# Attention logits from plain f32 queries and keys in 32-row tiles of the array

**Profiler page.** The page is one execution under the profiler, slowest core; times in us unless marked ns, Lnnn a source line. Parts: engine busy times, 40 slices in busy tenths (PEclk is TensorE's granted clock), DMA queues, the critical chain, the costliest instruction groups (busy, mean ns, idle before and its releaser), DMA issues.

```text
span 220.4 us, 3769 instructions; the slowest of 8 cores (216.7 to 220.4 us)
## 1 busy us (share of the span) xinstructions
PE 183.8 (83%) x1283; PEld 144.9 (66%) x1283; DVE 138.6 (63%) x353; ACT 123.2 (56%) x341; POOL 103.1 (47%) x185
## 2 busy tenths in 40 slices
PE   0499199998676799999988699879979999999990
PEld 0499199883554577545976485434439988889980
DVE  0249945563489956445579969872687753447655
ACT  2185048767656467441499969971026576465611
POOL 5089921563889873800025544694599910000000
PEclk9999769999969679999999769997997999999996
DMA  5999980000000004065000000000000000000001
GB/s 122 256 249 255 262 353 7 3 1 1 3 0 0 0 10 136 0 207 224 1 4 0 0 0 3 0 1 3 1 0 4 0 0 0 0 3 0 0 0 50
DMA packets 3100, 11.91 MB, mean 54 GB/s; under 512 B 451, under 2 KB 1418, under 8 KB 2826
## 3 DMA queue, kind: packets, MB, share of 16 engines
q1 hardware_dynamic: 2496, 11.33, 17.3%
q10 hardware_dynamic: 586, 0.36, 0.7%
HBM read 11.41 MB, written 0.27 MB: 53 GB/s over the span
## 4 chain that ended last, share of the span: by engine, by line
PE 58%; DVE 25%; ACT 9%; issue 3%; DMA 3%; SPq 0%; DVEq 0%
PE PS L820 9%; PE PS L797 8%; PE PS L721 5%; PE PS L675 5%; PE PS L634 5%; PE PS L425 3%; DMA haar<-in_haar 3%; PE PS L737 3%; DVE key_parts L1245 3%; PE PS L395 2%; DVE key_parts L1125 2%; ACT probs L1013 2%; PE PS L496 2%; PE PS L432 2%; DVE mx L1261 2%
## 5 line engine op out<-in xcount | busy, mean ns | idle before, releaser
L1268 POOL TENSOR_TENSOR zfactor<-zfactor,half_power 128x2 f32<-128x2 f32 x18 | 13.2, 732 | 32.5 <-ACT turned L1038 32.3
L675 PE MATMUL PS<-early,probs 128*128 128x128 f32 (+1 forms) x108 | 20.7, 308 | 8.4 <-ACT probs L1013 3.6
L1328 DVE TENSOR_TENSOR qh<-hid,qa 128x370 fp32r<-128x370 f32 x24 | 14.4, 605 | 18.2 <-ACT hid L1091 14.6
L1088 ACT ACTIVATE qa<-PS,late 128x370 fp32r<-128x370 f32 x24 | 13.7, 571 | 20.4 <-PE PS L820 20.4
L675 PEld LDWEIGHTS PS<-early,probs 128*128 128x128 f32 (+1 forms) x108 | 13.7, 159 | 14.7 <-issue 11.7
L1261 DVE TENSOR_REDUCE mx<-PS 128x2 f32<-128x356 f32 x36 | 18.6, 522 | 5.8 <-PE PS L639 4.9
L634 PE MATMUL PS<-key_parts,qa 128*128 128x356 f32 x48 | 19.2, 444 | 3.2 <-DVE key_parts L1245 2.9
L797 PE MATMUL PS<-qa,key_parts 128*128 128x370 f32 x72 | 20.3, 336 | 0.1
L1023 DVE COPY turned<-PS 128x384 f32<-128x384 f32 (+1 forms) x27 | 14.4, 538 | 6.6 <-PE PS L675 6.5
L1013 ACT ACTIVATE probs<-PS,zbias,zfactor 128x178 f32<-128x178 f32 x36 | 16.8, 562 | 2.0 <-DVE zbias L1277 2.0
L1013 ACT ACTIVATE probs<-PS,mx 128x178 f32<-128x178 f32 x36 | 12.5, 412 | 8.8 <-DVE mx L1261 8.8
(11 more groups left out here) (241 smaller groups left out, 507.7 us busy)
## 6 DMA issues: line engine op xcount, KB each, us to landing
w<-in_w SPq DMA_DIRECT2D x1, 2304.0 KB, 10.9
w<-in_w SPq DMA_DIRECT2D x1, 1536.0 KB, 21.6
w<-in_w_rest SPq DMA_DIRECT2D x2, 768.0 KB, 13.6
w_qk<-in_w_qk SPq DMA_DIRECT2D x2, 576.0 KB, 16.3
rows<-in_rows SPq DMA_DIRECT2D x1, 768.0 KB, 17.0
w_pw<-in_w_pw SPq DMA_DIRECT2D x1, 720.0 KB, 16.3
pl_cols<-in_pl_cols SPq DMA_DIRECT2D x1, 576.0 KB, 9.8
pg_cols<-in_pg_cols SPq DMA_DIRECT2D x1, 576.0 KB, 12.0
```

What stands on the lines that cost most here:

```text
L675: ins = nc.tensor.transpose(PS[:, bank, 128 * c:128 * c + n], probs[0:n, u % PRING].rearrange("p j t -> p (j t)")[:, 128 * c:128 * c + 128 ...
L1088: nc.scalar.activation(hid_hi[u % 3], PS[:, H_BANKS[u % 3], 0:XN], ACT.Relu, bias=b1[:, u:u + 1])
L1328: nc.vector.tensor_tensor(hid_lo[u % 3], hid[u % 2][:], hid_hi[u % 3], ALU.subtract).then_inc(lo_ready, 1)
```

**Old kernel.**

| measure | before |
|---|---|
| time, median of 3 runs | 221.59 us (221.39 to 222.62) |
| time of the profiled execution | 222.16 us |
| its span on the slowest core | 220.4 us |
| TensorE busy | 183.8 us (83%) |
| VectorE busy | 138.6 us (63%) |
| ScalarE busy | 123.2 us (56%) |
| GpSimd busy | 103.1 us (47%) |
| mean granted TensorE clock, slowest core | 0.921 |
| first logits of attention 1 / attention 2 | 62.2 us / 112.0 us |

**Computes.**

```python
# a tokenizer makes 50 image tokens (class token + 7x7) of each image; 128 text tokens are joined
# attention: 12 heads of 16 channels, N = 178 tokens, own token masked
qkv = (x @ w_qkv + b_qkv).reshape(b, n, 3, h, d)
attn = jnp.einsum('bihd,bjhd->bhij', q, k) * scale[None, :, None, None]
attn = jnp.where(mask[None, None], -jnp.inf, attn)
attn = jax.nn.softmax(attn, axis=-1)
out = jnp.einsum('bhij,bjhd->bihd', attn, v).reshape(b, n, c)
# second block: attention over z-scored logits (no mask), LayerNorm, 4 gated experts, LayerNorm
```

**Change tried.** Queries and keys stay plain f32 (`qT`, `kT`), one copy of each, 16 of every 32 rows filled. A logit product now reads only the 16 rows of one head, in a 32-row tile of the array, and takes one sample's 178 keys. The work unit is a cell: the texts of both samples for one head, or the images for both heads; three cells make a pair as before. Within `pe_logits` a text product (128 columns of the array) of one head is followed by an image product (64 columns) of the other head, which stands in another 32-row tile. The high and low parts, the zeroed block forms and the instructions that make them are gone. In the first attention VectorE now copies out 12 of the 18 turned tiles in place of 9, and ScalarE 6 in place of 9. The order of steps on each engine is rewritten pair by pair. The diff is cut to its core.

```diff
-        qT = sb("qT", [128, GROUPS * ZW + ZOVER])
+        qT = sb("qT", [128, GROUPS, QW])
+        kT = sb("kT", [128, GROUPS, T2])
...
-        qa = sb("qa", [128, GROUPS * ZW + ZOVER], F32R)
-        qh = sb("qh", [128, GROUPS * ZW + ZOVER], F32R)
-        qm = sb("qm", [128, GROUPS * ZW + ZOVER], F32R)
-        key_parts = sb("key_parts", [128, max(2 * HEADS * T2, UNITS * 2 * D)], F32R)
-        ka, kb = key_parts[:, 0:HEADS * T2], key_parts[:, HEADS * T2:2 * HEADS * T2]
...
+        TEXT_FIRST, TEXT_SECOND, IMAGE_CELL = range(CELLS_A_PAIR)
+        BANK_OF_CELL = {TEXT_FIRST: 0, IMAGE_CELL: 1, TEXT_SECOND: 2}
...
+        def pe_logits(pe, s, pair, half):
+
+            g, j = divmod(2 * pair, GH)
+            pe.wait_ge(q_ready, GROUPS * s + g + 1)
+            pe.wait_ge(k_ready, GROUPS * s + g + 1)
+            text = TEXT_SECOND if half else TEXT_FIRST
+            pe_wait_bank(pe, s, pair, text)
+            if half == 0:
+                pe_wait_bank(pe, s, pair, IMAGE_CELL)
+            other = 1 - half
+            if half:
+                pe.wait_ge(image_psum, PAIRS * s + pair + 1)
+            t, m = HW * (j + half), HW * (j + other)
+            for b in range(BC):
+                last = nc.tensor.matmul(by_two(bank_of(s, pair, text))[:, b, :], qT[t:t + HD, g, T * b:T * b + NTXT], kT[t:t + HD, g, T * b:T * b + T],
+                                        start=(b == 0), stop=(s == 1), skip_group_check=True)
+                image = nc.tensor.matmul(PS[64 * b:64 * b + 64, bank_of(s, pair, IMAGE_CELL), T * other:T * other + T],
+                                         qT[m:m + HD, g, T * b + NTXT:T * b + NTXT + 64], kT[m:m + HD, g, T * b:T * b + T],
+                                         start=(half == 0), stop=(s == 1), skip_group_check=True)
             if s == 0:
-                pe.wait_ge(kbt_ready, g + 1)
-            if u >= flight:
-
-                pe.wait_ge(p_ready, NL * s + u - flight + 1)
-            elif bank in Q_BANKS[s]:
-
-                pe.wait_ge(q_ready, GROUPS * s + Q_BANKS[s].index(bank) + 1)
-            elif bank in K_BANKS[s]:
-                pe.wait_ge(ka_ready, GROUPS * s + K_BANKS[s].index(bank) + 1)
-            still = tuple(enumerate(ZSTILL_AT)) if tile == IMAGES else ((tile, ZTEXT_AT[tile]),)
-            for q, k in ((qa, ka), (qh, kb)):
-                for b, o in still:
-                    keys = k[:, 2 * T2 * pair:2 * T2 * pair + 2 * T2].rearrange("p (j t) -> p j t", j=2)[:, :, T * b:T * b + T]
-                    ins = nc.tensor.matmul(by_head(bank), q[:, ZW * g + o:ZW * g + o + 128], keys, start=(q is qa and b == still[0][0]),
-                                           stop=(s == 1 and q is qh), skip_group_check=True)
+                last = pe_mask(text, bank_of(s, pair, text))
+            last.then_inc(l_psum, 1)
+            if half == 0:
+                image.then_inc(image_psum, 1)
+            else:
+                if s == 0:
+                    image = pe_mask(IMAGE_CELL, bank_of(s, pair, IMAGE_CELL))
+                image.then_inc(l_psum, 1)
+
+        def pe_mask(cell, bank):
+
+            own, m = ((NTXT, T), mask_img) if cell == IMAGE_CELL else ((0, NTXT), mask_txt)
+            return nc.tensor.matmul(by_two(bank)[:, :, own[0]:own[1]], ident_bf[:], m[:].unsqueeze(1).to_broadcast([128, 2, own[1] - own[0]]),
+                                    start=False, stop=True, skip_group_check=True)
...
-            flight = len(L_BANKS[s])
-            for u in range(NL + flight):
-                done = u - flight
-                if done >= 0:
-                    pe_turn_probs(pe, s, done)
-                if u < NL:
-                    pe_logits(pe, s, u)
-
-                if s and u == LAST_QUERIES:
-                    pe_queries(GROUPS - 1)
-                if s and u == LAST_KEYS:
-                    pe_keys(GROUPS - 1)
-                if s == 0 and u == 1:
-                    pe_values_of_images(0).then_inc(v_psum, 1)
-                if s and u == flight - 1:
+            pe_logits(pe, s, 0, 0)
+            if s:
+                pe_queries(GROUPS - 1)
+            else:
+                pe_values_of_images(0).then_inc(v_psum, 1)
+            pe_logits(pe, s, 0, 1)
+            if s:
+                pe_keys(GROUPS - 1)
+            for pair in range(PAIRS):
+                after = pair + 1
+                if after < PAIRS:
+                    pe_logits(pe, s, after, 0)
+                if pair:
+                    pe_turn_probs(pe, s, TILES * pair - 1)
+                elif s:
                     pe_values_of_texts(1, 0)
-                if s and done == 0:
+                if after < PAIRS:
+                    pe_logits(pe, s, after, 1)
+                if s and pair == 0:
                     pe_values_of_texts(1, 1).then_inc(v_psum, 1)
-                if s and done == 3:
+                if pair in (2, 4):
+                    pe_mix(pe, s, pair // 2 - 1, 0)
+                pe_turn_probs(pe, s, TILES * pair)
+                pe_turn_probs(pe, s, TILES * pair + 1)
...
-            def zero_keys(first, end):
-
-                for o in range(ZERO_RUN * first, ZERO_RUN * end, ZERO_RUN):
-                    nc.scalar.copy(kb[:, o:o + ZERO_RUN], kf[:, 0:ZERO_RUN])
-
             act.wait_ge(zeroed, 1)
-            zero_keys(0, 4)
...
-
-                for kind, out in enumerate((ztexts(qT, g), ztexts(qh, g), ztexts(qm, g))):
-                    ins = nc.scalar.activation(out, of_texts(bank), ACT.Identity, bias=qbias[:, g, kind:kind + 1],
-                                               scale=head_col((H_SCALE, H_SCALE_UP, H_SCALE_LOW)[kind], g))
-                ins.then_inc(qt_ready, 1)
+                nc.scalar.activation(of_group(qT, g)[:, :, 0:NTXT], of_texts(bank), ACT.Identity, bias=qbias[:, g:g + 1],
+                                     scale=head_col(H_SCALE, g)).then_inc(qt_ready, 1)
 
             def text_keys(g, bank):
                 act.wait_ge(kt_psum, g + 1)
-                act.wait_ge(keys_zeroed, 1)
-
-                nc.scalar.activation(k_up[:, g, :].rearrange("p (b j) -> p b j", b=BC), of_texts(bank), ACT.Identity,
-                                     bias=head_col(H_BK_UP, g), scale=head_col(H_UP, g))
-                act_keys(0, g, of_texts(bank), texts, range(GH)).then_inc(kt_ready, 1)
+                nc.scalar.activation(of_group(kT, g)[:, :, 0:NTXT], of_texts(bank), ACT.Identity, bias=head_col(H_BK, g)).then_inc(kt_ready, 1)
 
             depthwise(0)
             pointwise(0, lambda h: grid(loc[:, h, :]), ACT.Identity, C_PLP, 0, loc_ready)
...
-                p, of = (PS[:, K_BANKS[s][g], 0:T2], part) if s else (of_images(K_BANKS[s][g]), images)
-                nc.scalar.activation(of(kh, g), p, ACT.Identity, bias=0.0 if s else head_col(H_BK, g),
-                                     scale=head_col(H_GAMMA, g) if s else 1.0).then_inc(kh_ready, 1)
-                act_keys(s, g, p, of, ACT_HEADS).then_inc(ka_ready, 1)
+                if s:
+                    ins = nc.scalar.activation(kT[:, g, :], PS[:, K_BANKS[s][g], 0:T2], ACT.Identity, scale=head_col(H_GAMMA, g))
+                else:
+                    ins = nc.scalar.activation(of_group(kT, g)[:, :, NTXT:T], of_images(K_BANKS[s][g]), ACT.Identity, bias=head_col(H_BK, g))
+                ins.then_inc(k_ready, 1)
...
-            dve.wait_ge(poolc, 1)
-            for t in (qa, qh):
-                for g in range(GROUPS):
-                    nc.vector.tensor_copy(t[:, ZW * g + T:ZW * g + ZP], kf[:, 0:ZP - T])
-            for o in range(0, HEADS * T2, ZERO_RUN):
-                ins = nc.vector.tensor_copy(ka[:, o:o + ZERO_RUN], kf[:, 0:ZERO_RUN])
-            ins.then_inc(keys_zeroed, 1)
...
-            of, kof = (ztokens, part) if s else (zimages, images)
-
-            def queries(g):
-
-                dve.wait_ge(q_ready, GROUPS * s + g + 1)
-                for out, c in ((qh, H_UP), (qm, H_LOW)):
-                    ins = nc.vector.tensor_scalar(of(out, g), of(qT, g), head_col(c, g), None, ALU.mult)
-                ch.link(ins)
-                low_queries(nc.vector, g, of).then_inc(qa_ready, 1)
-
-            def high_and_low_keys(g):
-                dve.wait_ge(kh_ready, GROUPS * s + g + 1)
-                copies(g, ka, kh, DVE_HEADS)
-                dve.wait_ge(kf_ready, GROUPS * s + g + 1)
-                ch.link(nc.vector.scalar_tensor_tensor(out=kof(kl, g), in0=kof(kh, g), scalar=head_col(H_MINUS_UP, g), in1=kof(kf, g),
-                                                       op0=ALU.mult, op1=ALU.add))
-
-            def copies(g, out, of_all, heads_):
-
-                for j in heads_:
-                    r = slice(HW * j, HW * j + HW)
-                    ins = nc.vector.tensor_copy(kof(out[r], GH * g + j), kof(of_all[r], g))
-                return ins
-
-            def low_keys(g):
-                copies(g, kb, kl, range(GH)).then_inc(kb_ready, 1)
...
-                def text_parts(g):
-
```

(178 more changed lines are left out.)

153 lines of the change are left out of this document (50 added, 103 removed).

**Forecast.** It took no engine as full in attention 1 and ScalarE as the bound of attention 2. The sum was 221.6 - 8.4 - 1 - 1 = 211 us; it predicted 212 us, 8 times in 10 between 204 and 222.

**Effect.** Slower: a run takes 22.2% more time than it did.

The kernel after the change takes 271.84 us (median of 6 runs, 268.87 to 272.61) against 221.73 us (median of 6) before. The ratio is 1.2224, 95% interval 1.2151 to 1.2296: it is slower by 50 us. The profiled execution took 272.07 us, its span on the slowest core is 270.2 us.

A forecast was written before the change was run, and what follows sets the result against it.

The forecast's parts named there:

- The earlier start of attention 1: Before attention 1: dropping zero writes (about 4.4 us), text key copies (1.9) and waits for key parts (2.1) saves 8.4 us.
- I take them as little overlapped: TensorE gains nothing: Attention 1 logits: sixteen passes a pair take 2.4 us unoverlapped, 1.2 us overlapped, against about 1.5 us before; no TensorE gain.
- a lower clock: Named as adding to the loss from alternating widths, without its own size; the slower case came to 225 us.
- the strongest way to a slower kernel: Both attentions: alternating 128- and 64-column products makes a pair 4 us or more; 10 us or more come back.
- Shorter waits: Attention 1 gains about 1 us from shorter waits; attention 2 gains about 1 us with an earlier start.

**Why the prediction was wrong.**

The main cause of the 50 us is that TensorE's clock fell to half while its logit products ran one by one and took longer. Logits are now computed by products that read 16 of the array's 128 rows. Through nearly all of them the granted clock was at the lower level, 1.2 GHz (0.50 from 53.4 to 110 us in attention 1); over the two attentions it averaged 0.59 and 0.60, where it was 0.87 and 0.88 before. Two comparisons show that the small row tiles do it. With the same order and the same alternating widths, but all 128 rows read, the clock was 1.00 and 0.97 and the kernel took 224.2 us in place of 271.8. With one width and both products of a step in the same rows, the kernel took 213.0 us over 128 rows, at clocks of 1.00 and 0.93, and 250.6 us over 16 rows, at 0.63 and 0.65: there the clock alone is worth 35 to 38 us. Whether it is the few rows or the 32-row height of the tile, and how few are too few, was not tried; two alternating tiles of 64 rows kept 1.00 in attention 1. TensorE was hardly ever idle meanwhile (68.88 of 71.10 us of attention 1 busy), so its busy share in the profile did not warn of it. The Trainium skill (TensorE: Matmul & The Clock Gate, Part 1) lets the clock follow how busy TensorE is; of busy time as the profile counts it, this case's traces do not bear that out for products over 16 rows, since 97% busy went with 0.59. Among the kernels that read 128 rows the lower means did go along with more idle time: 95% busy with 1.00, 83% with 0.86.

The second half of the cause is the alternation of 128-column text products and 64-column image products. It keeps them from overlapping and adds about 0.17 us to each at the full clock: 0.44 to 0.50 us against 0.30 us for two passes. At half the clock a product takes 0.83 us on average against 0.59 us with one width. With all products 128 columns wide over 16 rows, in two row tiles, they overlapped two by two and the kernel took 223.1 us. The Trainium skill (TensorEngine Tiling (Array Packing), Tiling Modes, Key Properties) says that changing the tiling mode, as opposed to the tile, drains TensorE, and that different tiles run in parallel. The trace agrees with both: 0.17 us at each change of width, and starts 0.01 us apart in tiles of one form.

The two multiply each other. With all rows read, the alternation cost 224.2 - 213.0 = 11.2 us; with 16 rows it cost 271.8 - 223.1 = 48.8 us (this includes the overlap that it prevents). The alternation alone (224.2 us), or the 16 rows alone as long as products in two row tiles overlap (223.1 us), leaves the kernel near the 221.7 us of before. With both, attention 1 is longer by 33.0 us and attention 2 by 29.8 us, of which some 5 us stay even without either (last point below). Neither is "the" 50 us by itself, and the numbers cannot be added.

Point by point:

- The earlier start of attention 1 was forecast at 8.4 us: 4.4 us because VectorE no longer writes zeros before its first convolution, 1.9 us at the end of the tokenizer where ScalarE copied keys four times, 2.1 us for the key parts. It came to 10.2 us (first logits at 51.9 in place of 62.2 us). TensorE's first pointwise product began 4.0 us earlier (23.21 against 27.22 us), and the normalized image tokens were ready for the turn 8.0 us earlier (VectorE's last scaling began at 47.72 against 55.72 us), so the stretch between them gave 4.0 us where 1.9 us was counted. ScalarE is busy for 9.14 us in it in place of 18.87 us, and TensorE's clock is 1.00 in place of 0.92; which of the two gave the rest was not tried. The mechanism was right, the size somewhat low.
- "I take them as little overlapped: TensorE gains nothing" is the step that failed. That the products would hardly overlap was right. But the step put a pair's eight products at 2.4 us, counted the 0.9 us over the 1.5 us of before as nothing, and left the change of width out of the likeliest case, although the output projection, whose products also alternate between 128 and 64 columns, showed about 0.2 us for it. The eight products took 3.7 to 3.8 us a pair at the full clock and 6.7 us at half.
- The clock was kept in the sum as it was before. That is the larger omission: a lower clock was only named, with no price, as an addition to the strongest way to a slower kernel, the alternation of widths at 10 us or more, 225 us in all. Its part on the alternation was about right: at nearly the full clock the alternation cost 11.2 us and the kernel took 224.2 us. With the lower clock it was 271.8 us.
- Shorter waits were to give 1 us in either attention. Without both losses (128 rows, one width) attention 1 took 37.9 us against 38.1 us before and attention 2 took 48.7 us against 43.5 us. So attention 2 is slower by 5 us even then. In that run ScalarE's squares wait 6.6 us for VectorE's maxima in attention 2, against 0.4 us before, so the new order of steps is a likely reason; that was not tried by itself. The total of 213.0 us in that run is close to the forecast 212 us, but in part by luck: the earlier start gave more than forecast, and attention 2 lost 5 us where 1 us was to be gained.

**What to carry to other kernels.**

Before an operand form is split up into small row tiles, count how many of the array's rows a product reads, and look at the granted clock of the stretch in a short trial. In this kernel a pass over 16 rows took as long as one over 128 at the same clock, and with the 16-row products one by one the clock was halved for everything around them: six passes that transpose probabilities took 1.43 us from start to start, against 0.76 us at the full clock in the kernel with two 64-row tiles. Let products that are to overlap have the same tile form, and put products of another width together in blocks: grouping alone, one added loop header, took 28 us off. Where TensorE may become the limit of a stretch, price the stretch at both clock levels before anything is summed.

**What the runs showed of the hardware that was not expected.**

- The granted clock fell to its lower level with TensorE busy for 97% of the time. Reading 16 rows gave 0.59 to 0.65 over an attention that ran one product at a time, reading 128 rows 0.93 to 1.00. Two tiles of 64 rows in turn gave 1.00 and 0.86. Two overlapping tiles of 16 rows gave 0.79 and 0.72, with a stretch at 1.00 while they still ran, so few rows alone do not fix the level.
- Passes of the same width in two row tiles overlap: starts 0.00 to 0.02 us apart, and 0.15 us from one couple to the next, against 0.15 us for a single pass of 178 columns. Over 16 rows the same at half the clock, 0.30 us.
- Two 64-column products into the two halves of the output partitions overlap as well: four passes in 0.79 us at the lower clock, where two took 0.78 us with a change of width behind them.
